# A decoder layer on eight cores: x added inside the lag spectrum, the inverse transform formed transposed, and the rows of x1 turned back from it

## The chip, the cores and the metric

The kernel runs on the 8 cores of one Trainium2 chip. The batch is split, each core works alone on 2 of the 16 sequences, and no core sends anything to another. The metric is the device time in microseconds of the slowest core.

The engines of a core are named as the profile names them: PE (TensorE, with its weight loads as PEld), DVE (VectorE), ACT (ScalarE), POOL (GpSimd), and SP, which issues DMAs. An engine takes its instructions in the order in which they are written; between engines only semaphores order anything.

## The reference, cut to what matters

The input x is (16, 64, 512), two sequences of 64 rows on each core. The layer is an autocorrelation block, a cross attention and a low-rank feed-forward block, each followed by a layer norm of the sum with its input:

```python
f = rfft(x, axis=-1)
corr = irfft(f * conj(f), n=512)
weights, delay = top_k(corr, 6)
tmp_corr = softmax(weights)
# sum over the six lags of tmp_corr[lag] * x[(n + delay[lag]) % 512]
attn = sum(take(x, (n + delay) % 512) * tmp_corr)
x = layernorm(x + attn)                 # x1
x = layernorm(x + xattn(x, ctx_4096))   # keys and values from context and x1
x = layernorm(x + ffn(x))
```

Only the first of these blocks, up to the first layer norm, is touched. Everything is fp32.

## The kernel before, in words

A core holds its 128 rows (2 sequences of 64) and 512 features. Tensors come in two layouts. "Transposed" has features on the partitions, in four chunks of 128, and the 128 rows along the free axis: `XT` and `X1T` are [128, 4, 128]. "Rows" has the 128 rows on the partitions and the 512 features along the free axis: `ROWSB` is [128, 512].

The order of the work is written out by hand, as one instruction stream for each engine, with semaphores between them. Around the change it is this:

- **Loads.** SP issues `xT`, two transform tables, `ctab`, `ctx`, `wk`, `eye`, `inv`, then the row copy `xN` into `ROWSB` (256 KB), then `wv`, `b13` and the weights of queries and output.
- **Correlation.** PE transforms the folded x into two spectra (part 0 the even bins, part 1 the odd ones) in `xspec`. ACT squares them, PE transforms the squares back with `ctab`, DVE finds the six largest lags. ACT keeps a copy of the spectra in `XS`, with signs for a complex product (`keep_spectrum`, L528 to L533); for the DC bin, which shares partition 0 with the Nyquist bin, it writes a few elements again (L538, L539). ACT also forms the exponentials and their sum `ssum`.
- **Lag spectrum.** DVE masks the exponentials to the six lags (`WM`, L766) and folds them into `WF` (L767, L768). PE turns `WF` (`turn_pair`, L230) and transforms it (`spectrum`, L223) into `wspec`. DVE multiplies `wspec` by `XS` (L781) and adds the pairs (L782) into `PR`.
- **Inverse.** PE multiplies by the inverse table `IT` (L308). `PR` is the stationary operand, so the result comes out in rows: one product of 256 columns for part 0, then two of 128 columns for part 1, in three banks.
- **Mixing.** ACT has in the meantime formed the negated row mean of `ROWSB` (L563) and added it (L565), doubled as x1 has x twice. DVE adds the inverse, scaled by 1/`ssum` (`rsum`, L770, and its negative `nrs`, L771): one operation of 512 columns for part 0 (L787) and four of 128 for part 1 (L793).
- **x1 both ways.** PE turns `ROWSB` two chunks at a time (`turn_pair`, once after two mixings, once after four), and ACT copies the two banks into `X1T` (L572). DVE meanwhile measures the rows (`bn_stats` at L722, `bn_aggr` at L726), ACT takes the root (L508), DVE makes `RSTD` (L733 to L735) and the diagonal `DG` (L801).
- **Behind it.** PE fills its waits with products of the context: `context_keys` (L268) with `wk`, and `context_values` (L246) with `wv`, of which the first of four chunks stands ahead of the turns and three behind. Then come the first queries from `X1T` (`project_t`, L239), the product of `ONES` and `DG` that spreads `RSTD` over the partitions (L392), the rest of the first queries, the own keys from the normed `X1N`, and the own values (`own_values`, L253 to L255).
- **POOL.** The own values are split into a high and a low part. ACT rounds `wv` to `WVH` (L575); POOL forms the remainder `WVL` in two halves (L679, L682), then the remainder `X1L` of x1 (L685). Ahead of the first half POOL waits for `wv_hi` (L575), for `diag_done` (L801) and for `vc_ps`. `own_values` waits for `X1L`.
- **Row norm.** `norm_rows(0)` (L739) norms `ROWSB` in place. It is next read after the cross attention, by L882. That attention accumulates in bank 4 (`wo_acc`).

Of the kernel before, what the change touches and what calls it, by code (L numbers as in the profile page):

```python
# [10 lines left out]
ALU = mybir.AluOpType  # L11
# [3 lines left out]
P = 128  # L15
# [18 lines left out]
EPS = 1e-5  # L34
# [29 lines left out]

def decoder_layer(nc, xT, xN, ctxT, wkT, wvT, wqT, woT, w13, w2T, a13, b13, a2, b2, fwd, inv, ctab, eye, out):
    ctx = ExitStack()
    with ctx:
        def sb(name, shape, dt=F32):
            return ctx.enter_context(nc.sbuf_tensor(name, [P] + shape, dt))
# [35 lines left out]
        E1, WM, WF, WT = sb("E1", [D]), sb("WM", [D]), sb("WF", [D]), sb("WT", [KD, ROWS])  # L105
        T8, ngm, es6, ssum, rsum, nrs = sb("T8", [8]), sb("ngm", [1]), sb("es6", [TOPK]), sb("ssum", [1]), sb("rsum", [1]), sb("nrs", [1])
        PP, PR = sb("PP", [2, 4, ROWS]), sb("PR", [2, 2, ROWS])
        nm2 = sb("nm2", [1])

# [24 lines left out]

        xspec, corr_b, inv_b, turned, wspec, kproj, vproj = bk[0:2], bk[2:4], [bk[2], bk[1], bk[4]], bk[3:5], [bk[5], bk[0]], bk[6], bk[7]
        rstd_b, q_b, s_b, pt_b, pv_b, wo_acc = bk[3], bk[0:2], [bk[2], bk[5]], bk[3], [bk[6], bk[0], bk[6], bk[1]], bk[4]
# [3 lines left out]
        names = ["xT", "xN", "ctx", "fwd0", "fwd1", "inv", "ctab", "eye", "wk", "wv"]  # L140
        names += [f"wq{v}" for v in range(KV)] + [f"wo{v}" for v in range(KV)] + ["a13", "b13", "w13", "w2", "a2", "b2"]
# [6 lines left out]
            sem("lag_exp"), sem("sum6"), sem("wf_done"), sem("wt_ps"), sem("wt_act"), sem("wt_dve"))  # L148
        wspec_ps, prods_done, inv_ps, mean_ready, mixed = (
            sem("wspec_ps"), sem("prods_done"), sem("inv_ps"), sem("mean_ready"), sem("mixed"))  # L150
        kc_ps, vc_ps, kc_out, vc_out = sem("kc_ps"), sem("vc_ps"), sem("kc_out"), sem("vc_out")
# [21 lines left out]
        def _(sp):  # L173
            def load(name, dst, src):
                sp.dma_start(dst, src).then_inc(loaded[name], 16)  # L175
# [8 lines left out]
            load("inv", IT[:], inv)  # L184
            load("xN", ROWSB[:], xN)
            load("wv", WV, wvT)
# [24 lines left out]
        def _(pe):  # L211
# [149 lines left out]
            def out_pass(v, m, heads, wts, start=False, stop=False):  # L361
                return pe.matmul(wo_acc[:], heads[:, v % 2, m, :], wts[:, v, m, :], start=start, stop=stop)  # L362

            def project_out(v, m):

                pe.wait_ge(wo_hi, v + 1)
                pe.wait_ge(wo_lo, v + 1)
                pe.wait_ge(ot_hi, v + 1)
                pe.wait_ge(ot_lo, v + 1)
                out_pass(v, m, OTH, WOH, start=v == 0 and m == 0)  # L370
                out_pass(v, m, OTH, WOL)
                out_pass(v, m, OTL, WOH).then_inc(wo_ps, 1)
# [14 lines left out]
            pe.wait_ge(loaded["wq0"], 16)  # L387
            project_t(q_b[0], WQ[:, 0], X1T, q_ps, range(0, 2), x1t_out)

# [114 lines left out]
        def _(act):  # L504
            def root(n):

                act.wait_ge(measured, n + 1)
                act.activation(sd[:, n, :], mv[:, n, 1:2], ACT.Sqrt, bias=epsb[:]).then_inc(rooted, 1)  # L508

# [27 lines left out]
            nyquist = xspec[0][0:1, ROWS:2 * ROWS]  # L537
            act.activation(XS[0:1, 0, 1:3, :], nyquist.unsqueeze(1).to_broadcast([1, 2, ROWS]), ACT.Copy, scale=0.0).then_inc(x_kept, 1)  # L538
            act.activation(XS[0:1, 0, 3, :], nyquist, ACT.Copy).then_inc(x_kept, 1)  # L539
# [165 lines left out]
        def _(dve):  # L705
# [13 lines left out]

            def measure(n, half):  # L720
                c = slice(half * HALF, (half + 1) * HALF)
                mark(dve.bn_stats(st6[:, n, half, :], ROWSB[:, c]))  # L722

            def aggregate(n):
                settle()
                dve.bn_aggr(mv[:, n, :], st6[:, n].rearrange("p a b -> p (a b)")).then_inc(measured, 1)  # L726
                dve.wait_ge(measured, n + 1)
                mark(dve.tensor_scalar(vh[:], mv[:, n, 1:2], EPS, -0.5, ALU.add, ALU.mult))

# [7 lines left out]

            def norm_rows(n):
                dve.tensor_scalar(ROWSB[:], ROWSB[:], mv[:, n, 0:1], RSTD[:, n, :], ALU.subtract, ALU.mult).then_inc(normed, 1)  # L739

# [35 lines left out]
            for part in range(2):  # L776
# [25 lines left out]

            dve.wait_ge(x1t_out, 2)
            dve.wait_ge(rstd_ps, 1)
# [3 lines left out]
            link(dve.tensor_scalar(RB[:], rstd_b[:, 0:ROWS], SCALE, None, ALU.mult))  # L808
            norm_rows(0)

# [139 lines left out]
def _kernel_inputs(inp):  # L950
# [31 lines left out]
    for core in range(CORES):  # L982
        xc = x[core * BC:(core + 1) * BC].reshape(ROWS, D)
        cc = c[core * BC:(core + 1) * BC].reshape(ROWS, D)
        maps.append({"xT": t3(xc), "xN": np.ascontiguousarray(xc), "ctxT": t3(cc), **d})
    return maps


ORDER = ["xT", "xN", "ctxT", "wkT", "wvT", "wqT", "woT", "w13", "w2T", "a13", "b13", "a2", "b2", "fwd", "inv", "ctab", "eye"]

# [12 lines left out]
```

## Time and profile before

| | us |
|---|---|
| time, three runs | 79.16, 79.44, 79.46; median 79.44 |
| the profiled execution | 79.55 |
| its span, slowest core (core 6) | 77.8 |
| spans of the other cores | 76.6 to 77.7 |

| engine | busy us | share of the span | instructions |
|---|---|---|---|
| PE | 68.4 | 88% | 548 |
| PEld | 56.1 | 72% | 548 |
| DVE | 42.6 | 55% | 115 |
| ACT | 48.3 | 62% | 121 |
| POOL | 32.0 | 41% | 21 |

The profiled execution takes 1.75 us more than the span of its slowest core. The table of engines is that of core 1, whose span is 77.7 us; the page of the profile shows this core. Times in a timeline are counted from the start of a core's span. A row with "x4" holds four instructions in one line, and its duration runs from the start of the first to the end of the last. What stands in square brackets is how long the engine was idle before the row, and what ended that. In a chain of waits a piece ends where the next begins, which leaves out what overlaps; a matmul there is shorter than in the timeline. PE's granted clock stays between 0.979 and 0.996 of full speed on all cores.

### The profile page before, as it was taken

The page shows a single profiled execution, that of the slowest core. Times are in us where ns is not written, and L with a number is a line of the kernel's source. Part 1 is how long each engine was busy: PE and PEld are TensorE (multiplying, and loading weights), DVE is VectorE, ACT ScalarE, POOL GpSimd, SP SyncE. Part 2 cuts the span into 40 slices and gives each one's busy share as a digit, 9 for nine tenths or more (in the row PEclk, how much of TensorE's full clock was granted, in tenths as well). Part 3 has the DMA queues.
Part 4 walks back from the last instruction along what each step waited for, and adds up shares of the span by engine and source line. Part 5 has one row for each costly group of instructions (what it writes and reads, how often), then busy time and mean ns, then how long its engine had stood idle before and what let it go on. Part 6 is the DMA issues. An engine that isn't in the chain of part 4 may idle for free.

```text
span 77.7 us, 1496 instructions; the slowest of 8 cores (76.6 to 77.8 us)
## 1 busy us (share of the span) xinstructions
PE 68.4 (88%) x548; PEld 56.1 (72%) x548; DVE 42.6 (55%) x115; ACT 48.3 (62%) x121; POOL 32.0 (41%) x21
## 2 busy tenths in 40 slices
PE   3997994999999999999989999999999999999000
PEld 1355634999669999999969978678864999986000
DVE  1120497376960990246065737684127846899970
ACT  6133752692799619979997799991003687777010
POOL 6700000011009960692963936999950002950000
PEclk9999999999999999999999999999999999999997
DMA  0889989999999999972159988687000000000004
GB/s 0 267 99 230 311 280 319 315 317 344 335 338 332 316 367 324 344 249 59 18 181 312 258 284 268 238 303 281 17 0 0 0 0 0 0 0 0 0 0 135
DMA packets 4146, 14.46 MB, mean 186 GB/s; under 512 B 940, under 2 KB 1836, under 8 KB 3884
## 3 DMA queue, kind: packets, MB, share of 16 engines
q1 hardware_dynamic: 3996, 14.25, 58.5%
q10 hardware_dynamic: 144, 0.13, 0.5%
q8 instruction: 4, 0.07, 0.3%
q14 instruction: 2, 0.02, 0.0%
HBM read 14.05 MB, written 0.26 MB: 184 GB/s over the span
## 4 chain that ended last, share of the span: by engine, by line
PE 58%; DMA 12%; DVE 12%; ACT 8%; issue 3%; SPq 3%; DVEq 0%
PE bank L239 14%; DMA WKV<-in_wkT 12%; PE bank L362 11%; PE bank L454 5%; PE bank L268 4%; PE bank L335 4%; PE bank L246 3%; SPq L175 3%; PE bank L223 2%; PE bank L308 2%; PE bank L357 2%; PE bank L344 2%; ACT bank L607 2%; ACT WOH L589 2%; PE bank L458 2%
## 5 line engine op out<-in xcount | busy, mean ns | idle before, releaser
L690 POOL TENSOR_TENSOR WOL<-WO,WOH 128x1536 fp32r<-128x1536 f32 x4 | 13.8, 3460 | 8.5 <-ACT WOH L589 8.5
L262 PE MATMUL bank<-BUSY 128*128 128x512 bf16 x29 | 8.5, 449 | 1.2 <-DVE BUSY L746 1.2
L239 PE MATMUL bank<-XT,WQ 128*128 128x128 f32 x72 | 8.5, 275 | 0.0
L239 PEld LDWEIGHTS bank<-XT,WQ 128*128 128x128 f32 x72 | 8.3, 192 | 0.0
L512 ACT ACT_TABLE_LOAD x6 | 7.7, 1283 | 0.8 <-PEq L996 0.7
L702 POOL TENSOR_TENSOR PA<-Hb,A 128x344 f32<-128x344 f32 x3 | 3.6, 1228 | 8.2 <-DVE Hb L917 8.2
L262 PEld LDWEIGHTS bank<-BUSY 128*128 128x128 bf16 x29 | 3.0, 110 | 5.1 <-issue 1.9
L694 POOL TENSOR_TENSOR W13L<-W,WKVR 128x688 fp32r<-128x688 f32 (+1 forms) x2 | 6.3, 3163 | 0.1
L589 ACT ACTIVATE WOH<-WO 128x1536 fp32r<-128x1536 f32 x4 | 5.9, 1484 | 0.1
L670 POOL CAST B13H<-B 128x43 fp32r<-128x43 f32 x1 | 0.2, 219 | 13.7 <-DMA B<-in_b 13.7
L607 ACT ACTIVATE bank<-bank,nb 128x128 f32<-128x128 f32 x16 | 5.4, 338 | 0.6 <-DVE nb L823 0.5
L823 DVE TENSOR_REDUCE nb<-bank 128x4 f32<-128x512 f32 x4 | 2.8, 692 | 4.7 <-PE bank L335 4.7
L362 PE MATMUL bank<-WOH,OTH 128*128 128x512 f32 x12 | 4.8, 424 | 0.0
L335 PE MATMUL bank<-KC,QC 96*128 96x128 f32 x32 | 4.4, 279 | 0.2
L268 PE MATMUL bank<-CTX,WKV 128*128 128x128 f32 x24 | 3.5, 282 | 1.0 <-DMA WKV<-in_wkT 1.0
L335 PEld LDWEIGHTS bank<-KC,QC 96*128 96x128 f32 x32 | 3.9, 191 | 0.6 <-issue 0.6
L362 PE MATMUL bank<-WOL,OTH 128*128 128x512 f32 x12 | 4.4, 391 | 0.0
L634 ACT ACTIVATE XN<-ROWSB,m 128x512 f32<-128x512 f32 x1 | 0.7, 721 | 5.9 <-DVE m L884 5.9
L268 PEld LDWEIGHTS bank<-CTX,WKV 128*128 128x128 f32 x24 | 3.1, 191 | 1.7 <-issue 1.7
L679 POOL TENSOR_TENSOR WKVR<-WKV,WVH 128x768 fp32r<-128x768 f32 x1 | 1.8, 1807 | 5.6 <-ACT WVH L575 5.6
L362 PE MATMUL bank<-WOH,OTL 128*128 128x512 f32 x12 | 4.1, 392 | 0.0
L357 PE MATMUL bank<-PT,VB 128*32 128x192 f32 x48 | 3.5, 334 | 0.0
(176 smaller groups left out, 174.3 us busy)
## 6 DMA issues: line engine op xcount, KB each, us to landing
WQ<-in_wqT SPq DMA_DIRECT2D x4, 768.0 KB, 14.6
WO<-in_woT SPq DMA_DIRECT2D x4, 768.0 KB, 21.5
W<-in_w SPq DMA_DIRECT2D x1, 1376.0 KB, 9.1
A<-in_a SPq DMA_DIRECT2D x1, 1376.0 KB, 15.8
WKV<-in_wkT SPq DMA_DIRECT2D x1, 768.0 KB, 9.6
WKV<-in_wvT SPq DMA_DIRECT2D x1, 768.0 KB, 11.3
W<-in_w2T SPq DMA_DIRECT2D x1, 768.0 KB, 11.1
IT<-in_inv SPq DMA_DIRECT2D x1, 512.0 KB, 10.3
```

What stands on the lines that cost most here:

```text
L239: ins = pe.matmul(dst[:, m * P:(m + 1) * P], wts[:, k, m * P:(m + 1) * P], act[:, k, :], start=i == 0, stop=i == KD - 1)
L262: pe.matmul(dst[:], BUSY[:, 0:P], BUSY[:], start=True, stop=True)
L268: ins = pe.matmul(kproj[:, m * P:(m + 1) * P], WK[:, k, m * P:(m + 1) * P], CTX[:, k, :], start=i == 0, stop=i == KD - 1)
L335: ins = pe.matmul(s_b[v % 2][:, u * P:(u + 1) * P], q, KC[0:HD, v, 2 * b:2 * b + 2].rearrange("p a b -> p (a b)"), start=True, stop=True)
L357: pe.matmul(out[HPC * c:HPC * (c + 1), b], dims, heads[:, 0:CH], start=True, stop=True)
L362: return pe.matmul(wo_acc[:], heads[:, v % 2, m, :], wts[:, v, m, :], start=start, stop=stop)
L454: pe.matmul(b[:, 0:FQ], rows[:], wts[:, q, w, :], start=i == 0, stop=False)
L512: act.activation(junk[:, n, :], epsb[:], func)
L589: act.activation(WOH[:, v], WO[:, v], ACT.Copy).then_inc(wo_hi, 1)
L607: ins = act.activation(s_b[v % 2][:, u * P:(u + 1) * P], s_b[v % 2][:, u * P:(u + 1) * P], ACT.Exp, bias=nb[:, v % 2, u:u + 1], accum_out= ...
L690: pool.tensor_tensor(WOL[:, v], WO[:, v], WOH[:, v].bitcast(F32), ALU.subtract).then_inc(wo_lo, 1)
L694: pool.tensor_tensor(W13L[:, q], W13[:, q], W13H[:, q].bitcast(F32), ALU.subtract).then_inc(w13_lo, 1)
```

## The change

- **x in the lag spectrum.** `ssum` is added to the weight of lag 0 (one column of `WM`) before the fold. The inverse then gives `ssum` times x plus the sum over the lags, which is `ssum` times x1. The two DVE operations for 1/`ssum` go. As a layer norm takes the scale out, only its epsilon changes: `eps_x` is EPS times `ssum` squared, and stands in the root and in `vh` of the first norm.
- **The mean.** The real part of the DC bin is set to zero too (three rows of `XS` instead of two at L538), which takes the row mean out. The two ACT operations for the mean, L563 and L565, go.
- **The inverse transposed.** The table `IT` is now stationary and `PR` moves, so that the result is in features by rows. Each part has two outputs of 128 columns. Those of part 0 lie side by side in bank 2; ACT copies them to `EV`. DVE forms the four chunks of `X1T` from `EV` and the two banks of part 1, as sum and as difference (four operations of 128 columns).
- **x1 in rows.** PE turns the four chunks of `X1T` into bank 4 (`x1_rows`) once all four are there. DVE measures them there and `norm_rows` reads them there and writes `ROWSB`. ACT's two copies at L572 go. `project_out` waits for `normed` before it writes bank 4.
- **The order.** On ACT the rounding of `wv` (L575) stands ahead of the first root instead of behind it, and the copy to `EV` ahead of the copies of the context keys. The first queries no longer wait for `x1t_out`. `xN` is not loaded, and SP issues one DMA less ahead of `wv`.

```diff
@@ TensorE
-            for dst, part, c in ((inv_b[0], 0, slice(0, HALF)), (inv_b[1], 1, slice(0, P)), (inv_b[2], 1, slice(P, HALF))):
+            for part in range(2):
                 pe.wait_ge(prods_done, part + 1)
-                for im in range(2):
-                    ins = pe.matmul(dst[:, 0:c.stop - c.start], PR[:, part, im, :], IT[:, 2 * part + im, c], start=im == 0, stop=im == 1)
-                ins.then_inc(inv_ps, 1)
+                for k in range(2):
+                    for im in range(2):
+                        dst = inv_b[1 + k][:, 0:ROWS] if part else inv_b[0][:, k * ROWS:(k + 1) * ROWS]
+                        ins = pe.matmul(dst, IT[:, 2 * part + im, k * P:(k + 1) * P], PR[:, part, im, :],
+                                        start=im == 0, stop=im == 1)
+                    ins.then_inc(inv_ps, 1)
                 if part == 0:
                     context_keys(2, range(2, KD))
             pe.wait_ge(loaded["wv"], 16)
             context_values(range(0, 1))
 
-            for j in range(2):
-                pe.wait_ge(mixed, 2 * (j + 1))
-                turn_pair(j, ROWSB, x1_ps, (j, j + 2))
+            pe.wait_ge(x1t_out, KD)
+            for k in range(KD):
+                ins = pe.transpose(x1_rows[:, k * P:(k + 1) * P], X1T[:, k, :], EYE[:])
+            ins.then_inc(x1_ps, 1)
             context_values(range(1, 2))
             context_values(range(2, KD))
@@ ScalarE
-            act.wait_ge(loaded["xN"], 16)
-            act.activation(XN2[:], ROWSB[:], ACT.Copy, scale=-2.0 / D, accum_out=nm2[:]).then_inc(mean_ready, 1)
-            act.wait_ge(mean_ready, 1)
-            act.activation(ROWSB[:], ROWSB[:], ACT.Identity, bias=nm2[:]).then_inc(mean_ready, 1)
             load_table(1, ACT.Sqrt)
+            act.wait_ge(inv_ps, 2)
+            act.activation(EV[:], inv_b[0][:, 0:HALF].rearrange("p (k r) -> p k r", k=2), ACT.Copy).then_inc(even_kept, 1)
             act.wait_ge(kc_ps, 1)
             heads_out(lambda p, m: KCC[p, m], kproj, kc_out)
-
-            for part in range(2):
-                act.wait_ge(x1_ps, part + 1)
-                act.activation(X1T[:, part::2, :], turned[part][:, 0:HALF].rearrange("p (k r) -> p k r", k=2), ACT.Copy).then_inc(x1t_out, 1)
-            root(0)
             act.wait_ge(loaded["wv"], 16)
             act.activation(WVH, WV, ACT.Copy).then_inc(wv_hi, 1)
+            root(0)
@@ VectorE
+            dve.wait_ge(sum6, 1)
+            link(dve.tensor_tensor(WM[:, 0:1], WM[:, 0:1], ssum[:], ALU.add))
             dve.tensor_tensor(WF[:, 0:HALF], WM[:, 0:HALF], WM[:, HALF:D], ALU.add).then_inc(wf_done, 1)
             dve.tensor_tensor(WF[:, HALF:D], WM[:, 0:HALF], WM[:, HALF:D], ALU.subtract).then_inc(wf_done, 1)
-            dve.wait_ge(sum6, 1)
-            link(dve.reciprocal(rsum[:], ssum[:]))
-            link(dve.tensor_scalar(nrs[:], rsum[:], -1.0, None, ALU.mult))
+            dve.tensor_scalar(eps_x[:], ssum[:], ssum[:], EPS, ALU.mult, ALU.mult).then_inc(eps_x_set, 1)
...
-            dve.wait_ge(inv_ps, 1)
-            dve.wait_ge(mean_ready, 2)
-            both = ROWSB[:].rearrange("p (a n) -> p a n", a=2)
-            link(dve.scalar_tensor_tensor(out=both, in0=inv_b[0][:, 0:HALF].unsqueeze(1).to_broadcast([P, 2, HALF]),
-                                          scalar=rsum[:], in1=both, op0=ALU.mult, op1=ALU.add))
-            for j in range(2):
-                dve.wait_ge(inv_ps, 2 + j)
-                for k, sign in ((j, rsum), (j + 2, nrs)):
-                    c = slice(k * P, (k + 1) * P)
-                    dve.scalar_tensor_tensor(out=ROWSB[:, c], in0=inv_b[1 + j][:, 0:P], scalar=sign[:], in1=ROWSB[:, c],
-                                             op0=ALU.mult, op1=ALU.add).then_inc(mixed, 1)
+            dve.wait_ge(even_kept, 1)
+            for k in range(2):
+                dve.wait_ge(inv_ps, 3 + k)
+                odd = inv_b[1 + k][:, 0:ROWS]
+                dve.tensor_tensor(X1T[:, k, :], EV[:, k, :], odd, ALU.add).then_inc(x1t_out, 1)
+                dve.tensor_tensor(X1T[:, k + 2, :], EV[:, k, :], odd, ALU.subtract).then_inc(x1t_out, 1)
+            dve.wait_ge(x1_ps, 1)
+            dve.wait_ge(eps_x_set, 1)
             for half in range(2):
-                dve.wait_ge(mixed, 3 + half)
-                measure(0, half)
+                measure(0, half, x1_rows)
```

## Rows read from the trace of the kernel before

**Rows 1.** Spans and granted clocks of the cores.
```profile
core 1: 77.7 us, clock 0.993
...
core 5: 76.9 us, clock 0.986
core 6: 77.8 us, clock 0.979
```

**Rows 2.** Waits, core 6 first: line, releaser, total, times, longest.
```profile
PE bank L282 <- DMA CT<-in_ctab: 0.7, 1, 0.7
```

**Rows 3.** Waits of core 1, same columns.
```profile
PE bank L268 <- DMA WKV<-in_wkT: 1.0, 1, 1.0
```

**Rows 4.** Timeline of core 6: start, duration, engine, line, operation.
```profile
13.08 0.42 DVE L767 TENSOR_TENSOR WF<-WM 128x256 f32<-128x256 f32 x1
...
13.65 0.68 PE L230 MATMUL bank<-EYE,WF 128*128 128x128 f32 x4
13.76 0.15 DVE L770 RECIPROCAL rsum<-ssum 128x1 f32<-128x1 f32 x1
13.95 0.15 DVE L771 TENSOR_SCALAR nrs<-rsum 128x1 f32<-128x1 f32 x1
```

**Rows 5.** Timeline of core 1, the fold and the turns of the weights.
```profile
12.12 0.42 DVE L767 TENSOR_TENSOR WF<-WM 128x256 f32<-128x256 f32 x1
...
13.72 0.60 PE L230 MATMUL bank<-EYE,WF 128*128 128x128 f32 x4
```

**Rows 6.** Chain that ended last, core 6: start, length, piece.
```profile
17.77 0.87 PE bank L308 x4
...
19.08 0.89 PE bank L308 x8
19.97 0.65 PE bank L246 x2
20.62 0.63 PE bank L230 x4
21.25 1.94 PE bank L246 x6
...
28.79 0.38 PE bank L253
```

**Rows 7.** Timeline of core 6, DVE from the mixing to the diagonal.
```profile
19.63 0.35 DVE L793 SCALAR_TENSOR_TENSOR ROWSB<-bank,rsum,ROWSB 128x128 f32<-128x128 f32 x1 [0.21 <-PE bank L308]
...
20.41 0.34 DVE L793 SCALAR_TENSOR_TENSOR ROWSB<-bank,nrs,ROWSB 128x128 f32<-128x128 f32 x1
...
20.67 0.74 DVE L722 BATCH_NORM_STATS2 st<-ROWSB 128x6 f32<-128x256 f32 x2
...
22.67 0.29 DVE L801 TENSOR_SCALAR DG<-EYE,RSTD 128x128 f32<-128x128 f32 x1
```

**Rows 8.** Timeline of core 6, ScalarE, GpSimd and the value products.
```profile
19.63 0.84 ACT L551 ACTIVATE KC<-bank 32x128 f32<-32x128 f32 x3
...
21.90 1.47 ACT L575 ACTIVATE WVH<-WKV 128x1536 fp32r<-128x1536 f32 x1
...
23.50 1.81 POOL L679 TENSOR_TENSOR WKVR<-WKV,WVH 128x768 fp32r<-128x768 f32 x1 [5.87 <-ACT WVH L575]
...
27.34 1.27 POOL L685 TENSOR_TENSOR X1L<-XT,X1H 128x512 fp32r<-128x512 f32 x1
...
28.72 0.19 PEld L253 LDWEIGHTS bank<-WVH,X1H 128*128 128x128 f32 x1
```

**Rows 9.** Timeline of core 1, two adds with one operand in PSUM.
```profile
8.80 0.29 DVE L756 TENSOR_TENSOR CORR<-TE,bank 128x129 f32<-128x129 f32 x1 [4.39 <-PE bank L286]
...
9.00 0.28 DVE L757 TENSOR_TENSOR CORR<-TE,bank 128x128 f32<-128x128 f32 x1
```

**Rows 10.** Tile view of XT, core 1: minimum, median, maximum ns.
```profile
L807 DVE TENSOR_TENSOR XT<-X1T,bank x2: 417/419/421, 25.3 to 25.6; 128x256 f32<-128x256 f32 x2
```

**Rows 11.** Chain of core 6, four turns on TensorE.
```profile
40.20 0.66 PE bank L344 x4
```

More of the change, by code:

```diff
@@ L62, in dft_tables, with decoder_layer @@
     return fwd.astype(np.float32), inv.astype(np.float32), corr.astype(np.float32)
-def decoder_layer(nc, xT, xN, ctxT, wkT, wvT, wqT, woT, w13, w2T, a13, b13, a2, b2, fwd, inv, ctab, eye, out):
+def decoder_layer(nc, xT, ctxT, wkT, wvT, wqT, woT, w13, w2T, a13, b13, a2, b2, fwd, inv, ctab, eye, out):
     ctx = ExitStack()
@@ L105, in decoder_layer @@
         E1, WM, WF, WT = sb("E1", [D]), sb("WM", [D]), sb("WF", [D]), sb("WT", [KD, ROWS])
-        T8, ngm, es6, ssum, rsum, nrs = sb("T8", [8]), sb("ngm", [1]), sb("es6", [TOPK]), sb("ssum", [1]), sb("rsum", [1]), sb("nrs", [1])
+        T8, ngm, es6, ssum, eps_x = sb("T8", [8]), sb("ngm", [1]), sb("es6", [TOPK]), sb("ssum", [1]), sb("eps_x", [1])
         PP, PR = sb("PP", [2, 4, ROWS]), sb("PR", [2, 2, ROWS])
-        nm2 = sb("nm2", [1])
+        EV = sb("EV", [2, ROWS])
         st6, mv = sb("st6", [3, 2, 6]), sb("mv", [3, 2])
@@ L135, in decoder_layer @@
         xspec, corr_b, inv_b, turned, wspec, kproj, vproj = bk[0:2], bk[2:4], [bk[2], bk[1], bk[4]], bk[3:5], [bk[5], bk[0]], bk[6], bk[7]
+        x1_rows = bk[4]
         rstd_b, q_b, s_b, pt_b, pv_b, wo_acc = bk[3], bk[0:2], [bk[2], bk[5]], bk[3], [bk[6], bk[0], bk[6], bk[1]], bk[4]
@@ L138, in decoder_layer @@
             bk[3], bk[6], bk[6], [bk[0], bk[1], bk[2], bk[5]], [bk[7], bk[4], bk[6], bk[3]], [bk[7], bk[0], bk[1]], [bk[4], bk[6]])
-        names = ["xT", "xN", "ctx", "fwd0", "fwd1", "inv", "ctab", "eye", "wk", "wv"]
+        names = ["xT", "ctx", "fwd0", "fwd1", "inv", "ctab", "eye", "wk", "wv"]
         names += [f"wq{v}" for v in range(KV)] + [f"wo{v}" for v in range(KV)] + ["a13", "b13", "w13", "w2", "a2", "b2"]
@@ L148, in decoder_layer @@
             sem("lag_exp"), sem("sum6"), sem("wf_done"), sem("wt_ps"), sem("wt_act"), sem("wt_dve"))
-        wspec_ps, prods_done, inv_ps, mean_ready, mixed = (
-            sem("wspec_ps"), sem("prods_done"), sem("inv_ps"), sem("mean_ready"), sem("mixed"))
+        wspec_ps, prods_done, inv_ps, even_kept, eps_x_set = (
+            sem("wspec_ps"), sem("prods_done"), sem("inv_ps"), sem("even_kept"), sem("eps_x_set"))
         kc_ps, vc_ps, kc_out, vc_out = sem("kc_ps"), sem("vc_ps"), sem("kc_out"), sem("vc_out")
@@ L184, in _ @@
             load("inv", IT[:], inv)
-            load("xN", ROWSB[:], xN)
             load("wv", WV, wvT)
@@ L369, in project_out @@
                 pe.wait_ge(ot_lo, v + 1)
+                pe.wait_ge(normed, 1)
                 out_pass(v, m, OTH, WOH, start=v == 0 and m == 0)
@@ L387, in _ @@
             pe.wait_ge(loaded["wq0"], 16)
-            project_t(q_b[0], WQ[:, 0], X1T, q_ps, range(0, 2), x1t_out)
+            project_t(q_b[0], WQ[:, 0], X1T, q_ps, range(0, 2))
             pe.wait_ge(ones_set, 1)
@@ L507, in root @@
                 act.wait_ge(measured, n + 1)
-                act.activation(sd[:, n, :], mv[:, n, 1:2], ACT.Sqrt, bias=epsb[:]).then_inc(rooted, 1)
+                act.activation(sd[:, n, :], mv[:, n, 1:2], ACT.Sqrt, bias=(epsb if n else eps_x)[:]).then_inc(rooted, 1)
             def load_table(n, func):
@@ L537, in _ @@
             nyquist = xspec[0][0:1, ROWS:2 * ROWS]
-            act.activation(XS[0:1, 0, 1:3, :], nyquist.unsqueeze(1).to_broadcast([1, 2, ROWS]), ACT.Copy, scale=0.0).then_inc(x_kept, 1)
+            act.activation(XS[0:1, 0, 0:3, :], nyquist.unsqueeze(1).to_broadcast([1, 3, ROWS]), ACT.Copy, scale=0.0).then_inc(x_kept, 1)
             act.activation(XS[0:1, 0, 3, :], nyquist, ACT.Copy).then_inc(x_kept, 1)
@@ L718, in link, with measure @@
                 settle()
-            def measure(n, half):
+            def measure(n, half, rows=ROWSB):
                 c = slice(half * HALF, (half + 1) * HALF)
-                mark(dve.bn_stats(st6[:, n, half, :], ROWSB[:, c]))
+                mark(dve.bn_stats(st6[:, n, half, :], rows[:, c]))
             def aggregate(n):
@@ L727, in aggregate @@
                 dve.wait_ge(measured, n + 1)
-                mark(dve.tensor_scalar(vh[:], mv[:, n, 1:2], EPS, -0.5, ALU.add, ALU.mult))
+                mark(dve.tensor_scalar(vh[:], mv[:, n, 1:2], EPS if n else eps_x[:], -0.5, ALU.add, ALU.mult))
             def rstd(n):
@@ L736, in rstd, with norm_rows @@
                 dve.wait_ge(rstd_done, (1, 2, 4)[n])
-            def norm_rows(n):
-                dve.tensor_scalar(ROWSB[:], ROWSB[:], mv[:, n, 0:1], RSTD[:, n, :], ALU.subtract, ALU.mult).then_inc(normed, 1)
+            def norm_rows(n, rows):
+                dve.tensor_scalar(ROWSB[:], rows[:], mv[:, n, 0:1], RSTD[:, n, :], ALU.subtract, ALU.mult).then_inc(normed, 1)
             def norm_half(n, half):
@@ L801, in _ @@
             dve.tensor_scalar(DG[:], EYE[:], RSTD[:, 0, :], None, ALU.mult).then_inc(diag_done, 1)
-            dve.wait_ge(x1t_out, 2)
+            dve.wait_ge(x1t_out, KD)
             dve.wait_ge(rstd_ps, 1)
@@ L808, in _ @@
             link(dve.tensor_scalar(RB[:], rstd_b[:, 0:ROWS], SCALE, None, ALU.mult))
-            norm_rows(0)
+            norm_rows(0, x1_rows)
             dve.wait_ge(q_ps, 1)
@@ L984, in _kernel_inputs @@
         cc = c[core * BC:(core + 1) * BC].reshape(ROWS, D)
-        maps.append({"xT": t3(xc), "xN": np.ascontiguousarray(xc), "ctxT": t3(cc), **d})
+        maps.append({"xT": t3(xc), "ctxT": t3(cc), **d})
     return maps
-ORDER = ["xT", "xN", "ctxT", "wkT", "wvT", "wqT", "woT", "w13", "w2T", "a13", "b13", "a2", "b2", "fwd", "inv", "ctab", "eye"]
+ORDER = ["xT", "ctxT", "wkT", "wvT", "wqT", "woT", "w13", "w2T", "a13", "b13", "a2", "b2", "fwd", "inv", "ctab", "eye"]
 def kernel(**inputs):
```

## The prediction

> **What bounds the kernel now.** I read the spans of the cores first, then the waits for loads, then the chain that ended last, and last the timeline between microsecond 12 and 29, one engine at a time.
>
> The spans: the slowest core takes 77.8 us, core 1 takes 77.7 and core 5 takes 76.9, at nearly the same clock [rows 1]. What sets the cores apart lies early and is a load. On core 6 PE stood 0.7 us for the correlation table [rows 2], on core 1 it stood 1.0 us for the weights of the keys [rows 3]. Both loads are issued ahead of the row copy of x that the change drops. The profiled execution took 79.55 us, that is 1.75 us around the span of core 6, and 0.11 us over the median of 79.44.
>
> In the chain of core 6 the touched stage is PE nearly without a gap: inverse, one context chunk, the turns of the row tile, three more chunks, each piece starting where the last ended [rows 6]. The only slack is inside the piece of the turns, 0.63 us, as the last mixing on DVE ends at 20.41 + 0.34 = 20.75 [rows 7] and the turns at 21.25 [rows 6]. So the work that the change takes from DVE and ACT is worth only what it moves PE, and from 21.25 on PE has 1.94 us of context chunks of its own that hide any chain on the side.
>
> There is a second near-critical chain. POOL ends the low part of x1 at 27.34 + 1.27 = 28.61, and the value products load their weights at 28.72 [rows 8]. Their first piece takes 0.38 us in the chain [rows 6], about twice the 0.19 of its weight load [rows 8]: PE already waits there a little. This chain starts with the rounding of wv, which ends at 21.90 + 1.47 = 23.37, and POOL follows at 23.50 [rows 8]. Its other condition, the diagonal on DVE, was there at 22.67 + 0.29 = 22.96 [rows 7], that is 0.41 us before.
>
> **The change part by part**, on core 6, in microseconds of its timeline.
>
> 1. The weight of lag 0. One DVE operation on one column now stands between mask and fold. The two reciprocal rows are the nearest in shape: one of 0.15 and 0.19 from start to start [rows 4]. I take 0.19; the bounds are 0.15 and 0.34 (a 128-column operation of rows 7). On core 6 PE's turns begin 0.15 after the fold ends at 13.08 + 0.42 = 13.50 [rows 4], so PE slips by all of it. On core 1 the fold ended at 12.54 and the turns began at 13.72 [rows 5], late for the key weights: there it costs nothing. The two reciprocals that go stood behind the fold, while PE turned, and give nothing; neither does the scaled epsilon that comes.
>
> 2. ACT's mean (two passes over the rows) goes. Nothing on PE waited for it; it had only to be ahead of the mixing. Worth 0.
>
> 3. The inverse. Part 0 was two products of 256 columns in 0.87, and becomes four of 128; the four of part 1 took 0.89 [rows 6]. So +0.02. Part 1 starts at 19.08 + 0.19 + 0.02 = 19.29, its first output is there at 19.29 + 0.445 = 19.73, its second at 20.18.
>
> 4. Forming x1. The 512-column mixing of part 0 goes, but it lay beside PE's key products. DVE answered the first output of part 1 at 19.63, where half of 0.89 behind 19.08 is 19.53, so 0.10 later [rows 6, 7]. Now it starts at 19.84. Adds with one operand in PSUM take 0.29 and follow each other after 0.20 [rows 9]: starts at 19.84 and 20.04, then 20.29 (waits for the second output) and 20.49, end 20.78. The copy of part 0 by ACT is hidden: part 0 is complete near 18.85, and half a microsecond is left for it. The upper bound takes 0.34 from start to start, which puts the end at 20.52 + 0.68 = 21.20.
>
> 5. The turns. Before, two of four ran ahead of the last mixing, and the end lay 0.50 behind it (20.75 to 21.25). Now all four wait for all four adds. Four turns behind a DVE release took 0.66 elsewhere [rows 11]; with 0.05 for the release I take 0.72. They end at 20.78 + 0.72 = 21.50. PE would have been ready at 19.29 + 0.89 + 0.65 = 20.83 [rows 6], so it stands a little. Against 21.25 PE is 0.25 late. The floor, with the adds hidden, is 20.83 + 0.44 = 21.27.
>
> 6. The statistics. Before they ran beside the turns, from 20.67 to the diagonal's end at 22.96, 2.29 in all [rows 7]. Now they start when the turns have ended, at 21.54, and end at 23.83. PE has context chunks to 23.44 and then half of the queries, so it doesn't wait for the diagonal. ACT must be free for the root: its key copies ended at 19.63 + 0.84 = 20.47 [rows 8], now 0.2 later, and the rounding follows to 22.14; the statistics of both halves are complete at 21.54 + 0.74 = 22.28 [rows 7]. That cover is only 0.14 and what follows it on DVE; if it went, every microsecond of the excess would go into POOL's start.
>
> 7. POOL. The rounding now ends at about 22.14, 1.2 us sooner, but the diagonal ends at 23.83, which replaces 23.37 as the last condition. POOL's chain starts 0.46 later, with the same three operations behind it, so the low part of x1 is there 0.46 later. PE, 0.25 late by itself, waits for it. What stands behind on PE is the scores, the second queries, and through these ACT. The DVE and ACT work from the first norm to the first scores shifts by the smaller 0.25 or gets shorter, and covers nothing new. From there the chain is PE, ACT and DVE with no load in it, and I let it move as a whole.
>
> 8. The load. 256 KB fewer and one issue less on SP bring wv and the later weights sooner. PE waits for none of these in this execution. Worth 0; the low bound is in the third rival.
>
> 9. The row norm reads PSUM; nobody waits for its result until the attention ends. The new wait ahead of the output products is long satisfied. Worth 0.
>
> Sum on core 6: +0.46, of which 0.19 + 0.02 + 0.04 reaches PE by itself and 0.21 more comes by POOL. Span 78.26, time 80.01 by the profiled execution, 79.90 by the median. On core 1, without the 0.19, the span is 77.7 + 0.27 = 77.97, so core 6 stays the slowest.
>
> A price that the trace can be asked about: statistics and adds now read PSUM. Adds of 256 columns took 0.42 with both operands in SBUF [rows 4] and 0.419 with one in PSUM [rows 10], so I charge nothing. The Trainium skill (VectorE: DVE Perf Modes, the section on the TRN2 errata) gives VectorE 58 cycles plus the columns from SBUF and 120 from PSUM; by it two statistics would cost an estimated 0.13 us more and the time would be 80.03. The trace disagrees with it for the adds; for statistics no row of before reads PSUM.
>
> **The rivals.**
>
> - *The slowest core is one that waited for the key weights, or POOL is not the last wait.* For it: cores 1 and 6 are only 0.1 apart, and the early slip is then covered. The shift is 0.27 on such a core, or 0.25 where only PE's own lateness counts: 79.71 by the median. Against it: rows 8 show POOL already last at the value products.
> - *DVE costs more than the nearest rows.* The small add at its upper bound and the adds at theirs end 0.42 + 0.15 later. PE is 0.8 late, POOL 1.0: 80.4. Against it: adds of this shape did overlap [rows 9].
> - *Faster: the dropped load relieves the early loads.* The eight cores read 2 MB less in the first microseconds. If the correlation table and key weights land before they are needed, cores 6 and 1 fall to the level of core 5, 76.9 [rows 1], and with 0.46 the time is 76.9 + 0.46 + 1.75 = 79.1. It decides from a table that lands 0.7 us sooner on core 6. Against it: both loads are issued ahead of the dropped one, in one queue.
> - *The statistics find ACT busy* (the change doesn't reach what it moves the rounding for). If wv or the key copies end over 0.3 us later than worked out, the root waits and the time is 80.2 and more.
>
> **How the numbers follow.** The forecast has 0.45, the first rival 0.23, the second 0.18, the faster one 0.10, the last 0.04. The likeliest value is 79.90. The range goes from 79.3, between the faster rival and the first, to 80.5, just over the second. What a measurement of this kernel can tell from no change is about 0.5%, 0.40 us, so from 79.84 it is slower. The forecast lies just over that line: I give two thirds of it to slower (0.30) and one third to same. With the second rival and the last that is 0.50 slower; same is 0.15 + 0.23 + some of the faster case, 0.41; faster 0.09.
>
> **What would show it.** Right: the turns of X1T end about 0.25 us later than those of before, PE stands 0.1 to 0.3 us ahead of them, POOL's first remainder follows the diagonal by 0.13 instead of the rounding, and the value products start 0.46 later, with a wait for POOL on PE. Wrong: if that wait isn't there, step 7 falls; if the turns end as before, the adds were cheaper than step 4 has them; if cores 1 and 6 no longer wait for their loads, step 8 falls.

## The result and the profile after

The changed kernel takes 79.75 us (median of 19 runs) against 79.44 for the kernel before (19 runs). The ratio is 1.0046, with a 95% interval of 1.0026 to 1.0066, so it is slower by 0.37 us, between 0.2 and 0.5. The forecast was 79.9. Some executions fall in a slower state; the ratios and their intervals leave these out, while the medians in this document hold them.

The profiled execution took 79.64 us. The spans of four of its cores:

```profile
core 0: 76.8 us, clock 0.974
...
core 2: 76.5 us, clock 0.974
...
core 4: 77.9 us, clock 0.979
...
core 7: 77.8 us, clock 0.990
```

Here too the cores differ by more than the change is worth, 76.5 to 77.9 [rows 1], and again the difference is there ahead of the changed work: the first correlation row starts at 7.94 us on core 2 and at 9.18 on core 7, which stood 1.3 us for the correlation table. So spans of the slowest cores can't be subtracted. What can is the length of a stage between two instructions of the same core. On the cores that didn't wait for the key weights the first two of these lengths agree within 0.03 us and the third within 0.06:

| stage, us from start to start | before (core 6) | after (core 4) | difference |
|---|---|---|---|
| first correlation row on DVE to the first turn of the lag weights | 9.75 to 13.65, 3.90 | 9.06 to 13.15, 4.09 | +0.19 |
| turns of the lag weights to the first scores | 13.65 to 29.90, 16.25 | 13.15 to 29.72, 16.57 | +0.32 |
| scores to the sum behind the attention (DVE) | 29.90 to 57.87, 27.97 | 29.72 to 57.74, 28.02 | +0.05 |

The 0.05 of the last row is no more than the cores of one execution differ by (27.96 to 28.01 before, 27.98 to 28.04 after). From the sum to the end is 19.9 us, with another 0.2 on cores 4 and 5 of after, where the last stores landed later. The chain that ended last, on core 4 (start, length, piece):

```profile
13.15 0.68 PE bank L230 x4
...
17.26 0.89 PE bank L310 x8
...
18.60 0.89 PE bank L310 x8
19.49 0.65 PE bank L246 x2
20.14 0.62 PE bank L320 x4
20.79 0.77 DVE st L721 x2
...
22.80 0.30 DVE DG L796
23.32 1.81 POOL WKVR L678
25.20 1.83 POOL WKVR L681
27.17 1.28 POOL X1L L684
28.59 0.41 PE bank L253
```

Before, this stretch of the chain was PE alone [rows 6]. Now it leaves PE behind the turns of X1T (L320) and runs over the statistics, the diagonal and three POOL operations back to the value products at L253. The timeline of core 4 over the same stretch (start, length, engine, line, operation):

```profile
12.38 0.16 DVE L767 TENSOR_TENSOR WM<-WM,ssum 128x1 f32<-128x1 f32 x1
...
19.16 0.29 DVE L787 TENSOR_TENSOR X1T<-EV,bank 128x128 f32<-128x128 f32 x1 [1.53 <-PE bank L310]
...
19.76 0.28 DVE L788 TENSOR_TENSOR X1T<-EV,bank 128x128 f32<-128x128 f32 x1
20.01 1.48 ACT L573 ACTIVATE WVH<-WKV 128x1536 fp32r<-128x1536 f32 x1
...
20.09 0.66 PE L320 MATMUL bank<-EYE,X1T 128*128 128x128 f32 x4
...
20.79 0.76 DVE L721 BATCH_NORM_STATS2 st<-bank 128x6 f32<-128x256 f32 x2 [0.75 <-PE bank L320]
...
22.80 0.29 DVE L796 TENSOR_SCALAR DG<-EYE,RSTD 128x128 f32<-128x128 f32 x1
...
25.42 2.86 PE L239 MATMUL bank<-XT,WKV 128*128 128x128 f32 x24
...
25.79 0.81 DVE L738 TENSOR_SCALAR ROWSB<-bank,mv,RSTD 128x512 f32<-128x512 f32 x1
...
28.59 0.41 PE L253 MATMUL bank<-WVH,X1H 128*128 128x384 f32 x1 [0.30 <-POOL X1L L684]
```

The four adds run from 19.16 to 19.76 + 0.28 = 20.04. In the chain PE has no gap there: the context chunk reaches to 20.14, and the four turns take 0.62, as the four of before did with 0.63 [rows 6]. The rounding of wv (L573) ends at 21.49, nearly two microseconds ahead of POOL. In the view of the waits, core 4, POOL and PE now name the releasers that the forecast named (total, times, longest):

```profile
POOL WKVR L678 <- DVE DG L796: 7.3, 1, 7.3
...
PE bank L253 <- POOL X1L L684: 0.3, 1, 0.3
```

Of before the same place has the rounding of wv as the releaser of POOL's first remainder [rows 8].

### The profile page after: what moved, and what is told of

It reads as the page before. It is cut to its first block, busy times and chain, and to the rows that moved or that the text cites. A ratio compares the mean times of both kernels' runs of the same rounds, so it can differ in the third digit from the quotient of the medians.

```text
span 77.9 us, 1497 instructions; the slowest of 8 cores (76.5 to 77.9 us)
## 1 busy us (share of the span) xinstructions
PE 68.9 (89%) x552; PEld 56.9 (73%) x552; DVE 41.4 (53%) x114; ACT 46.7 (60%) x117; POOL 32.0 (41%) x21
## 4 chain that ended last, share of the span: by engine, by line
PE 49%; DVE 19%; ACT 8%; DMA 7%; POOL 6%; issue 4%; SPq 2%; DVEq 0%; POOLq 0%
PE bank L366 11%; DMA CT<-in_ctab 7%; PE bank L239 7%; PE bank L459 5%; PE bank L339 4%; PE bank L268 3%; PE bank L223 2%; POOL WKVR L681 2%; POOL WKVR L678 2%; PE bank L310 2%; PE bank L361 2%; PE bank L348 2%; ACT bank L606 2%; ACT WOH L588 2%; PE bank L463 2%
## 5 line engine op out<-in xcount | busy, mean ns | idle before, releaser
L239 PE MATMUL bank<-XT,WQ 128*128 128x128 f32 x72 | 8.5, 275 | 0.0
L239 PEld LDWEIGHTS bank<-XT,WQ 128*128 128x128 f32 x72 | 8.3, 192 | 0.0
L833 DVE COPY PT<-bank 128x512 f32<-128x512 f32 x4 | 2.7, 687 | 1.4 <-PE bank L348 1.4
L223 PE MATMUL bank<-NEG,DT 128*64 128x128 f32 x16 | 3.5, 303 | 0.0
```

The source lines that it names most:

```text
L223: ins = pe.matmul(dst[c, im * ROWS:(im + 1) * ROWS], DT[:, part, table * P + S * t:table * P + S * (t + 1)], src[:, 2 * part + k, :] if pl ...
L239: ins = pe.matmul(dst[:, m * P:(m + 1) * P], wts[:, k, m * P:(m + 1) * P], act[:, k, :], start=i == 0, stop=i == KD - 1)
```

## The experiments

Each kernel's time is compared with the kernel before on the same chip. "Turns to scores" is the second stage of the table above, "rows to turns" the first, each on a core that doesn't wait for the key weights.

| kernel | ratio to before, 95% interval | rows to turns | turns to scores |
|---|---|---|---|
| before | 1 | 3.90 | 16.25 |
| changed | 1.0046, 1.0026 to 1.0066 | 4.09 | 16.57 |
| no wait for the diagonal | 1.0171, 1.0127 to 1.0214 | 4.09 | 17.34 |
| wait ahead of the second remainder | 0.9998, 0.9966 to 1.0030 | 4.09 | 16.03 |
| column on ACT | 1.0051, 1.0026 to 1.0076 | 3.89 | 16.57 |
| both | 0.9969, 0.9943 to 0.9994 | 3.90 | 16.02 |
| row copy loaded again | 1.0075, 1.0045 to 1.0104 | 4.09 | 16.56 |
| rounding behind the root | 1.0106, 1.0057 to 1.0155 | 4.09 | 16.87 |
| before, POOL freed | 0.9975, 0.9950 to 0.9999 | 3.89 | 16.03 |
| changed, another chip | 1.0100, 1.0049 to 1.0151 | 4.09 | 16.57 |
| column on ACT, that chip | 1.0134, 1.0080 to 1.0189 | 3.90 | 16.57 |
| before with one more add, that chip | 1.0035, 1.0009 to 1.0062 | 4.09 | 16.24 |

### POOL's wait for the diagonal taken away

```diff
             pool.wait_ge(wv_hi, 1)
-            pool.wait_ge(diag_done, 1)
             pool.wait_ge(vc_ps, 1)
             pool.tensor_tensor(WVL[:, 0:2], WV[:, 0:2], WVH[:, 0:2].bitcast(F32), ALU.subtract).then_inc(wv_lo, 1)
```

> The changed kernel without POOL's wait for the diagonal ahead of the first remainder of wv. Theory (POOL's chain, started by the diagonal, holds the value products back by 0.33 us): POOL starts when wv is rounded and the first two context chunks are done, about 1.7 us sooner. Small DVE operations and the diagonal then run beside POOL. If they go on unhindered, the value products start 0.3 to 0.45 us sooner, after the turns of the lag weights 14.6 instead of 15.0 to 15.4, and the time is 0.3 to 0.4 us below the changed kernel. If DVE operations with both operands in SBUF, or the diagonal, stand behind POOL's operations (each 1.8 us), the diagonal ends 0.5 to 2.5 us later than before and PE waits for it: slower by up to 1.5 us. Rival (the value products wait for nothing but PE's own order): no change in either case.

Measured: 80.69 us, by the ratios 1.2% over the changed kernel. Core 3, timeline:

```profile
22.04 1.80 POOL L677 TENSOR_TENSOR WKVR<-WKV,WVH 128x768 fp32r<-128x768 f32 x1 [6.00 <-ACT WVH L573]
...
22.77 1.10 DVE L732 SCALAR_TENSOR_TENSOR y<-y,vh 128x1 f32<-128x1 f32 x1
...
23.93 1.81 POOL L680 TENSOR_TENSOR WKVR<-WKV,WVH 128x768 fp32r<-128x768 f32 x1
24.10 1.72 DVE L795 TENSOR_SCALAR DG<-EYE,RSTD 128x128 f32<-128x128 f32 x1
...
25.96 0.46 PE L397 MATMUL bank<-DG,ONES 128*128 128x128 f32 x2 [1.08 <-DVE DG L795]
```

POOL starts as hoped, but DVE stops. The operation at L732 (two operands of one column, both in SBUF), 0.22 us otherwise, takes 1.10 and ends at 23.87, just behind POOL's end at 22.04 + 1.80 = 23.84. The diagonal (L795, 0.29 otherwise) takes 1.72 and ends at 25.82, behind POOL's second end at 25.74. Then PE stands 1.08 us for it. The wait for the diagonal thus has a purpose: it keeps POOL off DVE. The Trainium skill (SBUF — State Buffer, Who interferes with whom) says that a VectorE instruction with two SBUF inputs contends with a GpSimd instruction that reads SBUF, and that one in a 2-port mode, which `tensor_scalar` can enter, contends too, where whoever issues first gets the shared pair for the whole instruction and the other is fully blocked. L732 is of the first kind and L795 a `tensor_scalar`; both rows agree with it.

### The wait moved to the second remainder

```diff
-            pool.wait_ge(diag_done, 1)
             pool.wait_ge(vc_ps, 1)
             pool.tensor_tensor(WVL[:, 0:2], ...).then_inc(wv_lo, 1)
             pool.wait_ge(wv_lo, 1)
+            pool.wait_ge(diag_done, 1)
             pool.wait_ge(vc_ps, 2)
             pool.tensor_tensor(WVL[:, 2:4], ...).then_inc(wv_lo, 1)
```

> The changed kernel with POOL's wait for the diagonal moved from the first remainder to the second. Theory: the first remainder runs beside the statistics. If small DVE operations stand behind it, they go on when it ends, the diagonal is late by 0.5 to 1.0 us, just when PE asks for it (1.1 us after it is there now), and the low part of x1 is still there 0.6 us sooner than now: the value products start 0.3 to 0.45 us sooner, the time is 0.3 to 0.4 us below the changed kernel. Rival (the wait for POOL costs nothing): no change.

Measured: 79.41 us, by the ratios 0.38 below the changed kernel, and the stage from turns to scores falls from 16.57 to 16.03, by 0.54. Core 0, timeline:

```profile
22.03 1.81 POOL L677 TENSOR_TENSOR WKVR<-WKV,WVH 128x768 fp32r<-128x768 f32 x1 [4.92 <-ACT WVH L573]
...
22.75 1.10 DVE L733 SCALAR_TENSOR_TENSOR y<-y,vh 128x1 f32<-128x1 f32 x1
...
24.08 0.29 DVE L796 TENSOR_SCALAR DG<-EYE,RSTD 128x128 f32<-128x128 f32 x1
...
24.50 1.82 POOL L681 TENSOR_TENSOR WKVR<-WKV,WVH 128x768 fp32r<-128x768 f32 x1 [0.67 <-DVE DG L796]
...
25.82 2.86 PE L239 MATMUL bank<-XT,WKV 128*128 128x128 f32 x24
...
26.69 1.27 POOL L684 TENSOR_TENSOR X1L<-XT,X1H 128x512 fp32r<-128x512 f32 x1 [0.37 <-ACT X1H L582]
...
28.44 0.42 PE L253 MATMUL bank<-WVH,X1H 128*128 128x384 f32 x1
```

One small operation (L733) still stands behind POOL, 1.10 instead of 0.22. The diagonal ends at 24.37, 3.39 us behind the start of the context chunks that follow the turns of X1T (20.98 here) instead of 2.50, and PE doesn't notice: its product with it starts at 24.71, as early behind these chunks as in the changed kernel. The low part of x1 is there at 26.69 + 1.27 = 27.96 and the value products start at 28.44, so nothing stands for POOL any more. The stage gains 0.1 more than I expected. So 16.03 is the length of this stage when PE's own order decides, and the changed kernel's PE stood 0.54 us for POOL.

The same can be read from the key products (the 24 of L239) ahead of the value products. From the start of the one to the start of the other it is 28.44 - 25.82 = 2.62 us here and 28.59 - 25.42 = 3.17 in the changed kernel, 0.55 more, though the wait that the profile names there is only 0.30. In the kernel before (core 6, timeline) it is 2.82, and the profile names no wait at all:

```profile
25.93 2.86 PE L239 MATMUL bank<-XT,WKV 128*128 128x128 f32 x24
28.75 0.41 PE L253 MATMUL bank<-WVH,X1H 128*128 128x384 f32 x1
```

The duration of such a row, 2.86 with an end that the profile models, is longer than the 2.62 after which the next products can start. A wait shorter than this overlap doesn't show as idle time.

### The weight of lag 0 formed by ACT

```diff
+            act.wait_ge(sum6, 1)
+            act.activation(WM[:, 0:1], E1[:, 0:1], ACT.Identity, bias=ssum[:]).then_inc(col_set, 1)
...
-            link(dve.scalar_tensor_tensor(out=WM[:], in0=REP[:, 0:D], scalar=LOW, in1=E1[:], op0=ALU.is_le, op1=ALU.mult))
-            dve.wait_ge(sum6, 1)
-            link(dve.tensor_tensor(WM[:, 0:1], WM[:, 0:1], ssum[:], ALU.add))
+            link(dve.scalar_tensor_tensor(out=WM[:, 1:D], in0=REP[:, 1:D], scalar=LOW, in1=E1[:, 1:D], op0=ALU.is_le, op1=ALU.mult))
+            dve.wait_ge(col_set, 1)
```

Lag 0 is always the largest, so its mask is one.

> The changed kernel with the weight of lag 0 (its exponential plus the sum) formed by ACT, while DVE masks the other 511 columns; DVE no longer adds a column between mask and fold. Theory (that add costs 0.20 us on every core that doesn't wait for the key weights): the time from the first correlation row on DVE to the first turn of the weights goes from 4.09 back to 3.89 us, the rest is as in the changed kernel, the time 0.1 to 0.2 us below it. Rival (the early loads set the slowest core, the add is hidden behind them): no change.

Core 6, timeline:

```profile
12.34 0.69 DVE L768 SCALAR_TENSOR_TENSOR WM<-REP,E 128x511 f32<-128x511 f32 x1
...
12.55 0.29 ACT L551 ACTIVATE WM<-E,ssum 128x1 f32<-128x1 f32 x1
...
13.07 0.42 DVE L770 TENSOR_TENSOR WF<-WM 128x256 f32<-128x256 f32 x1
```

ACT's column ends at 12.84, beside the mask, and the fold follows the mask by 0.04. The stage is 3.89 as in the kernel before: the 0.20 is that one add. Yet the time didn't fall by the 0.1 to 0.2 that I expected: 1.0051 against 1.0046, with intervals that overlap. A second comparison, below, didn't settle it either.

### Both edits

> The two edits together: the column on ACT, and the wait for the diagonal ahead of the second remainder only. Theory: they add up, 0.5 to 0.6 us below the changed kernel, 0.1 to 0.2 us below the kernel before. Rival (one wait takes the place of the other): no more than the better of the two alone.

Measured: 79.11 us, 0.9969 of the kernel before, the only version of the changed kernel whose interval lies below 1. Both stage lengths are those of the single edits, 3.90 and 16.02. Against the wait moved alone it is 0.23 us less by the ratios, but the intervals overlap. The sum of 0.6 under the changed kernel is as expected (by the ratios 0.0077 of 79.44, 0.61).

### The row copy of x loaded again

```diff
             load("inv", IT[:], inv)
+            load("xN", XROWS[:], xN)
             load("wv", WV, wvT)
```

> The changed kernel with the row copy of x (256 KB) loaded again at its old place in SP's order, into a tile that nothing reads. Theory (the dropped load is worth nothing, as what PE waits for is issued ahead of it): the time is that of the changed kernel within 0.1 us, and the stage times on PE, DVE and POOL are the same within 0.05 us; only b13 and the later weights land later, by 0.5 to 2 us. Rival (the dropped load relieved the correlation table and the key weights): PE waits longer for these two, and the time rises by 0.3 us or more.

Measured: 1.0075 (1.0045 to 1.0104), which by the ratios is 0.23 us over the changed kernel, where I expected at most 0.1, with an interval that overlaps that of the changed kernel, and the same stages, 4.09 and 16.56. The first wait of POOL is for b13, issued behind the load. With the load again (core 0) and without it (changed kernel, core 4):

```profile
POOL B13H L672 <- DMA B<-in_b: 13.9, 1, 13.9
```

```profile
POOL B13H L669 <- DMA B<-in_b: 11.9, 1, 11.9
```

So the later loads do land about 2 us sooner without the copy, and none of the stages measured here uses it. A gain of two or three tenths in the early loads isn't excluded by the two intervals; it is neither shown nor ruled out.

### The rounding of wv behind the root, as before

```diff
             heads_out(lambda p, m: KCC[p, m], kproj, kc_out)
+            root(0)
             act.wait_ge(loaded["wv"], 16)
             act.activation(WVH, WV, ACT.Copy).then_inc(wv_hi, 1)
-            root(0)
```

> The changed kernel with ACT's order of before: the rounding of wv behind the first root. Theory (POOL's start is the later of diagonal and rounding, and PE waits for POOL): the root isn't earlier, the rounding ends about 0.4 us behind the present start of POOL, so POOL starts 0.35 to 0.45 us later and the value products and scores with it: score behind the turns of the weights at 16.95 to 17.0 instead of 16.57 us, the time up by 0.4 us. Rival (PE's own order decides): no change.

Core 2, timeline:

```profile
22.45 0.29 ACT L513 ACTIVATE sd<-mv,eps_x 128x1 f32<-128x1 f32 x1 [1.84 <-DVE mv L725]
...
22.65 1.47 ACT L574 ACTIVATE WVH<-WKV 128x1536 fp32r<-128x1536 f32 x1
...
23.42 0.29 DVE L796 TENSOR_SCALAR DG<-EYE,RSTD 128x128 f32<-128x128 f32 x1
...
24.25 1.81 POOL L678 TENSOR_TENSOR WKVR<-WKV,WVH 128x768 fp32r<-128x768 f32 x1 [6.51 <-ACT WVH L574]
```

The rounding ends at 24.12 and POOL follows by 0.13; the stage is 16.87, 0.30 more (I expected 0.4; POOL follows the rounding by 0.13 where in the changed kernel it follows the diagonal by 0.23, which gives 0.1 back). The time is 80.43 us, by the ratios 0.48 more, with an interval too wide to tell that from 0.30. So a later start of POOL makes the scores later just as an earlier one made them earlier, and the new place of the rounding saves the change 0.30.

### The kernel before with POOL freed in the same way

The rounding of wv stands ahead of the two copies to `X1T`, and the wait for the diagonal ahead of the second remainder. Nothing of the change is in it.

> The kernel before with the same freedom for POOL: the rounding of wv ahead of the two copies of X1T on ACT, and the wait for the diagonal ahead of the second remainder only. Theory (PE stood about 0.14 us for POOL in the kernel before as well, and its own order is otherwise full): score behind the turns of the weights at 16.10 instead of 16.24 us, the time down by 0.1 to 0.15 us. So of the 0.53 us that this freedom gave the changed kernel, 0.1 to 0.2 would be there without the change. Rival (the kernel before gains as much, 0.4 us or more): then the value products waited longer for POOL than the 0.2 us of their first piece.

Core 5, timeline (PE stood 0.5 us for the key weights on it, ahead of these rows):

```profile
21.97 1.81 POOL L678 TENSOR_TENSOR WKVR<-WKV,WVH 128x768 fp32r<-128x768 f32 x1 [3.54 <-ACT WVH L570]
...
22.94 0.86 DVE L734 SCALAR_TENSOR_TENSOR y<-y,vh 128x1 f32<-128x1 f32 x1
...
26.17 0.55 DVE L739 TENSOR_SCALAR ROWSB<-ROWSB,mv,RSTD 128x512 f32<-128x512 f32 x1
```

Measured: 79.18 us, 0.9975, and 16.03 from turns to scores, where I expected 16.10. The kernel before stood 0.22 us for POOL, not 0.14, close to the 0.20 by which 2.82 exceeds 2.62 above. More important: 16.03 is also the length in the changed kernel with the same freedom. With POOL out of the way the new inverse, the adds, and the four turns cost PE neither more nor less than the old mixing and its turns; what is left of the change is the column, 0.20. The row norm (L739) goes the same way as the rows of the first experiment: 0.55 us here, where POOL ends at 26.27 just behind its start, and 0.81 in the changed kernel, where it reads PSUM. In the kernel before POOL was busy until 27.19 and again from 27.34 (core 6):

```profile
26.29 1.19 DVE L739 TENSOR_SCALAR ROWSB<-ROWSB,mv,RSTD 128x512 f32<-128x512 f32 x1
```

### The changed kernel, the column on ACT, and the add alone, on another chip

> The changed kernel itself, on the chip of the next two, so that they have it beside them. Theory: 0.3 to 0.5 us above the kernel before, and again 4.09 us from the first correlation row to the turns and 16.57 from there to the scores on the cores that don't wait for the key weights.

> The column on ACT once more, now beside the changed kernel. Theory (the 0.20 us of the stage reach the end): 0.1 to 0.25 us below the changed kernel of the same chip. Rival (early loads hide it in the slowest core): the same time within 0.05 us.

> The kernel before with one more DVE operation between mask and fold: the sum added to the weight of lag 0, into a tile that nothing reads. Nothing else is changed. Theory (step 1 alone): the stage from the first correlation row to the turns goes from 3.89 to 4.09 us, scores stay 16.24 behind the turns, the time rises by 0.1 to 0.2 us. Rival (early loads hide it): no change of the time.

The last one adds to the kernel before only this, ahead of the fold:

```diff
+            dve.wait_ge(sum6, 1)
+            link(dve.tensor_tensor(EXTRA[:], WM[:, 0:1], ssum[:], ALU.add))
```

Core 1 of it, timeline:

```profile
11.94 0.69 DVE L766 SCALAR_TENSOR_TENSOR WM<-REP,E 128x512 f32<-128x512 f32 x1
...
12.67 0.16 DVE L768 TENSOR_TENSOR EXTRA<-WM,ssum 128x1 f32<-128x1 f32 x1
12.86 0.43 DVE L769 TENSOR_TENSOR WF<-WM 128x256 f32<-128x256 f32 x1
```

The mask ends at 12.63, the fold starts at 12.86, 0.23 later instead of 0.04. The stage is 4.09, the scores stay at 16.24, and the time is 79.91 against 79.56, ratio 1.0035 or 0.28 us (0.07 to 0.49), where I expected 0.1 to 0.2: step 1 alone, in a kernel where nothing else moved, gives a slowdown that can be told from none.

The other two missed what I expected of their times. The changed kernel took 80.29 us, 0.8 by the ratio over the kernel before and not 0.3 to 0.5, with the first correlation row at 9.93 on its slowest core instead of 9.06; the column on ACT took 81.01 (79.92 at best), more than the changed kernel and not less, and its slowest core stood for the key weights (waits of core 5):

```profile
PE bank L269 <- DMA WKV<-in_wkT: 2.2, 1, 2.2
```

A core that stands 2.2 us for the key weights hides the add in any case, as on core 1 of the kernel before [rows 3]. The stages are those of the other runs, so I put the longer times down to the early loads; that rests on one profiled execution of each and isn't shown. This comparison can't tell what the column is worth in the time. That the edit takes 0.20 out of the stage is shown in every run of it; what it brings to the time of the changed kernel stays open.

## Why the prediction was right, and where its steps were off

The forecast was 79.90 by the median, with 79.3 to 80.5 around it. It came out at 79.75. The order of events was as forecast: the diagonal sets POOL's start, and POOL the value products. The number is nearer than its terms deserve, as said below the list.

1. *The column*, 0.19: measured 0.19 to 0.20, here and alone in the kernel before. Right.
2. *The mean on ACT*, 0: right; ACT stood idle ahead of the copy to `EV`.
3. *The inverse*, +0.02: the pieces take 0.89 and 0.89, as said.
4. *The adds.* 0.56 behind the start of part 1, where I had 0.55; their end 1.44 behind, where I had 1.49.
5. *The turns.* They end 20.76 - 18.60 = 2.16 behind the start of part 1; I had 2.21 after, against 2.17 before. From the turns of the lag weights to the next context chunks it is 7.44 us in both kernels. PE by itself was late by the column alone, 0.19, and not by 0.25. I had PE stand for the adds ahead of the turns, as a sign of being right; in the chain it has no gap there. The adds end 0.05 sooner than in the sum and are hidden behind the context chunk, so this term, 0.04, was nothing. The floor of the step was too low: even with the adds hidden the four turns took 0.62 in the chain, not 0.44.
6. *The statistics*, 2.29: measured 23.09 - 20.79 = 2.30. From PSUM the two took 0.76 together against 0.74 from SBUF [rows 7], so 0.02 more. The cycle table of the Trainium skill (VectorE: DVE Perf Modes, the section on the TRN2 errata) would give an estimated 0.13 more. The trace disagrees with it here too.
7. *POOL.* The diagonal does replace the rounding as the last condition, and PE does wait for X1L. Two terms were mis-sized. POOL answered the diagonal after 23.32 - 23.09 = 0.23 us; I took the 0.13 of its answer to ACT. It isn't the engine that makes this difference: with the wait ahead of the second remainder POOL followed the diagonal by 0.13 (24.08 + 0.29 to 24.50). Where the 0.10 comes from stays open. And of the 0.27 of this stage I gave 0.06 to PE itself and 0.21 to POOL, where all 0.32 are POOL's: the kernel before already stood 0.22 for it, where I had read a little, up to 0.2, and the changed one stands 0.54. With the column the sum is 0.51 instead of 0.46.
8. *The load*, 0: no stage shows it, but with the load back the time was 0.23 over the changed kernel, within the noise. Two or three tenths in the early loads stay open.

On core 4 the two stages are 0.51 longer and the time rose by 0.37 (0.2 to 0.5). Had the terms been sized right, the forecast would have been higher and further from the measured time, so part of its nearness is luck. The forecast charged the column to the slowest core in full. In some executions the slowest core may be one that waits for the key weights, where the column costs nothing. That was the first rival, with 0.27; on such cores turns to scores grew from 16.14 (core 1 before) to 16.49 (core 0 after), by 0.35. How often such a core is the slowest was not counted, so its share in the 0.14 between the two numbers is argued and not shown.

The slower rival (adds that don't overlap) fell with the rows at 19.16 to 19.76, 0.2 apart. The faster one fell too: its time was 79.1, and the correlation table was still waited for, by up to 1.3 us, without the row copy.

What I didn't foresee is how much lay behind the wait I had named. I costed POOL's chain at 0.21 because I compared it with PE's own lateness, and never asked what PE would do if POOL's wait were gone: the stage shrinks by 0.54 us, more than the whole slowdown.

## What to carry to other kernels

When an engine's chain is moved, ask of every wait list which entry is last now, and not only which was last before: here an entry that had 0.4 us to spare (the diagonal) became the one that decides, since its producer was put behind the turns. When a guard keeps two engines off their shared ports, place it at the first instruction that must not be hit instead of at the head of the chain; one blocked operation of 1.1 us inside a slack costs nothing, while two cost 0.77. An operation of one column between two steps of a chain lengthens the chain by 0.20 us, though it touches one column; an idle engine took it off the chain, but what that brings to the time wasn't shown.

## What the runs showed of the hardware

- POOL's subtractions of 128x768 in fp32 block a VectorE operation with two SBUF operands even if it has one column: 0.22 becomes 1.10 us. A 128x128 scaling from SBUF to SBUF goes from 0.29 to 1.72. Operations with one operand in PSUM weren't slowed: the two of L802 took 0.75 and the row norm from PSUM 0.81 beside POOL (changed kernel, core 4). The statistics from PSUM, 0.76 for two, had always ended before POOL began.
- A row norm of 128x512 took 1.19 us from SBUF beside POOL, 0.55 from SBUF where POOL ended 0.10 behind its start, and 0.81 from PSUM. A norm from SBUF with POOL idle all along wasn't measured.
- POOL's first remainder began 0.23 us behind the diagonal on VectorE in the changed kernel, and 0.13 behind the rounding on ScalarE where that came last; its second began 0.13 behind the diagonal.
- A row of 24 fp32 products on TensorE lasts 2.86 us, but the next products start 2.62 behind its start when nothing holds them: up to 0.24 us of waiting leave no idle time in the profile, which models a matmul's end.
- Cores of the same execution start the first correlation row up to 1.85 us apart (7.90 to 9.75 in the kernel before), ahead of the work that the change touches; part of it is the wait for the correlation table (0.7 us on the last of them). The first two stage lengths agree within 0.03 us on cores that don't wait for the key weights, so a change of 0.2 us is read from them and not from the time.
